# Moving the experts' first layer away from the softmax's exponential in a slot-scheduled kernel

**Trace summary.** The page is one execution under the profiler, slowest core; times in us unless marked ns, Lnnn a source line. Parts: engine busy times, 40 slices in busy tenths (PEclk is TensorE's granted clock), DMA queues, the critical chain, the costliest instruction groups (busy, mean ns, idle before and its releaser), DMA issues.

```text
span 616.8 us, 15682 instructions
## 1 busy us (share of the span) xinstructions
PE 522.3 (85%) x5315; PEld 404.9 (66%) x5315; DVE 331.1 (54%) x1728; ACT 240.8 (39%) x1312; POOL 190.2 (31%) x499
## 2 busy tenths in 40 slices
PE   6668699869978999799969996998979779878882
PEld 6244286457847885588558955796458667757772
DVE  2883345466546565566556654666455444443437
ACT  1111223224553364526462446244352434443344
POOL 0426645143523443243414251425124111100000
PEclk9957755555795569556965597557655555555558
DMA  7600000000000000000000000000000000000001
GB/s 236 202 1 1 2 1 2 1 2 2 2 3 1 2 2 3 2 2 0 0 0 0 0 0 0 0 1 2 2 1 2 3 1 2 3 1 2 2 0 36
DMA packets 8086, 8.00 MB, mean 13 GB/s; under 512 B 1751, under 2 KB 6492, under 8 KB 8028
## 3 DMA queue, kind: packets, MB, share of 16 engines
q1 hardware_dynamic: 8028, 7.26, 3.8%
HBM read 6.74 MB, written 0.52 MB: 12 GB/s over the span
## 4 chain that ended last, share of the span: by engine, by line
PE 59%; DVE 19%; ACT 10%; issue 6%; POOL 2%; DMA 2%; SPq 1%; DVEq 0%; ACTq 0%; POOLq 0%
PE gates_bank L521 8%; PE y_bank L564 8%; PE k_bank L466 7%; PE k_bank L489 6%; PE gates_bank L525 4%; PE k_bank L446 4%; DVE cell L1002 3%; PE h_bank L552 3%; PE y_bank L552 3%; ACT cell_bank L690 3%; DVE cell_prod L999 3%; PE gates_bank L505 3%; ACT cell L677 3%; DVE h_hi L1006 2%; PE q_bank L453 2%
## 5 line engine op out<-in xcount | busy, mean ns | idle before, releaser
L521 PEld LDWEIGHTS gates_bank<-h_hi,wl_parts 128*128 128x128 f16 x2040 | 93.7, 109 | 62.7 <-DVE h_hi L1006 55.2
L765 POOL TENSOR_TENSOR r_lo<-r_full,r_hi 128x4 f16<-128x4 f32 x256 | 52.0, 203 | 237.1 <-ACT r_full L668 236.7
L999 DVE SCALAR_TENSOR_TENSOR cell_prod<-cell 128x8 f32<-128x8 f32 x256 | 46.7, 183 | 145.6 <-ACT cell L677 143.4
L521 PE MATMUL gates_bank<-h_hi,wl_parts 128*128 128x4 f16 x2040 | 97.0, 169 | 27.2 <-DVE h_hi L1006 26.2
L677 ACT ACTIVATE cell<-gates_bank 128x16 f32<-128x16 f32 x256 | 47.2, 185 | 138.2 <-PE gates_bank L525 134.1
L564 PE MATMUL y_bank<-gel,fw_s 128*128 128x128 f32 x280 | 86.3, 448 | 0.7 <-ACT gel L650 0.2
L690 ACT ACTIVATE cell_bank<-cell 128x4 f32<-128x4 f32 x256 | 45.4, 177 | 87.6 <-DVE cell L1002 87.4
L1006 DVE SCALAR_TENSOR_TENSOR h_hi<-cell,cell_bank 128x4 f16<-128x4 f32 x256 | 40.4, 158 | 63.7 <-ACT cell_bank L690 63.7
L717 POOL TENSOR_TENSOR prod<-q_s,kd_s 128x384 f32<-128x384 f32 x64 | 64.0, 1003 | 25.7 <-ACT q_s L638 15.8
L564 PEld LDWEIGHTS y_bank<-gel,fw_s 128*128 128x128 f32 x280 | 68.3, 325 | 5.2 <-ACT y_all L660 1.6
L552 PE MATMUL y_bank<-x,fw_s 128*128 128x128 f32 x160 | 47.3, 390 | 22.1 <-ACT gel L650 21.8
(11 more groups left out here) (183 smaller groups left out, 929.3 us busy)
## 6 DMA issues: line engine op xcount, KB each, us to landing
fw_s<-in_fw SPq DMA_DIRECT2D x10, 256.0 KB
x_in<-in_xT SPq DMA_DIRECT2D x1, 512.0 KB, 3.5
wk_s<-in_wk SPq DMA_DIRECT2D x1, 512.0 KB, 4.3
wv_s<-in_wv SPq DMA_DIRECT2D x1, 512.0 KB, 5.9
wq_s<-in_wq SPq DMA_DIRECT2D x1, 512.0 KB, 5.6
spread_f<-in_spread SPq DMA_DIRECT2D x1, 512.0 KB
wo_s<-in_wo SPq DMA_DIRECT2D x1, 512.0 KB, 6.3
out_y<-acc SPq DMA_DIRECT2D x1, 448.0 KB, 3.3
```

Of the source, the lines that this page charges most:

```text
L521: pe.matmul(gates_ps[half][:, gate, col, :], wl_parts[:, part, gate * P:(gate + 1) * P], h_hi[:], start=False, stop=False, skip_group_chec ...
L999: dve.scalar_tensor_tensor(cell_prod[:], cell[:, 0:2, :], 1.0, cell[:, 3:5, :], ALU.add, ALU.mult).then_inc(cell_prod_ready, 1)
```

**Timings so far.**

| | before |
|---|---|
| median of 3 runs | 615.97 us |
| profiled execution: its own time | 618.61 us |
| profiled execution: span | 616.8 us |
| TensorE matmul busy | 522.3 us (85%) |
| VectorE busy | 331.1 us (54%) |
| ScalarE busy | 240.8 us (39%) |
| mean granted TensorE clock | 0.632 |

**Reference program.**

```python
x = x + attention(x)     # 16 heads, softmax over 4 keys: one from cond, three neighbours
x = x + rnn(x)           # tanh recurrence over 256 steps
x = x + lstm(x)          # 256 steps
# experts: 4 gated and one shared, hidden size 512
for e in range(4):
    h = gelu(x @ ew1[e] + eb1[e]);  y = h @ ew2[e] + eb2[e]
    out = out + w_be[:, e][:, None, None] * mask[e][None, :, None] * y
shared = gelu(x @ sw1 + sb1) @ sw2 + sb2
x = x + out + shared
```

**Patch.** The counts for the iterations with an LSTM are new. Before, W1 took one unit in each of slots 0 to 9, one in slot 15 and three in each of slots 16 to 18, and W2 slots 19 to 31 with one or two each. Now W1 takes two units in each of slots 0 to 9, slots 10 to 15 take none, and W2 takes two in each of slots 16 to 19 and one in each of slots 20 to 31. Order and number of the units stay.

```diff
 BESIDE_LSTM = Experts([(layer, n) for layer in (W1, W2) for n in range(NET)],
-                      [1] * 10 + [0] * 5 + [1] + [3] * 3 + [2] * 5 + [1] * 2 + [2, 1, 1] * 2)
+                      [2] * 10 + [0] * 6 + [2] * 4 + [1] * 12)
```

**Outcome.** The edit saved 3.0% of the run time.

The changed kernel takes 596.06 us (median of 4 runs, 591.35 to 599.43) against 614.87 us for the kernel before (median of 4 runs, 612.91 to 627.19). The ratio is 0.9699, with a 95% interval of 0.9609 to 0.9789: about 3% faster. Every ratio in this document compares only the executions within 1.5% of the fastest one of their kernel, so it can differ from the ratio of the medians. The profiled execution took 599.43 us, with a span of 597.6 us against 616.8 us.

A forecast was written before the change was run, and what follows sets the result against it. Each slot was taken to last as long as the longer of the LSTM's loop and TensorE's filler work. About minus 5 us from five blocks and minus 10 us from the clock led to 601 us, range 584 to 617 us.

The forecast's parts named there:

- the largest term, 10 us from the clock: From slot 19 to slot 4: a shorter slot 18 stall keeps the clock up longer in some blocks, about minus 10 us.
- the places of the units: Slots 0 to 9, 16 to 18 and 20 to 29: about minus 1.1 us a block, minus 5 us over five blocks.
- The number of loads does not fall, and the second goes to slot 0: Second load moves to the next block's slot 0: slot 18 shrinks by 2.8 us, slot 0 grows by about 1.5 us.
- Slots 0 to 9 dearer by 3.5 us a block: Each gets one more hidden matmul pair, about 0.45 us at the halved clock, 0.25 us at full: plus 3.5 us.
- Slots 16-17 and the thinned slots 20 to 29 give back 3.3 us a block: These slots, where TensorE was taken to be full, give back about 3.3 us in a block.
- The way to the other side, 622 us: Slot 0's load idles TensorE, the clock falls, doubled units of slots 0 to 9 run at 0.50; about 622 us; slower 0.08.

**Why the prediction was right, and where it was not.**

The forecast was 601 us, faster, with a range of 584 to 617 us; 596.06 us was measured. The direction was right and the size near, but the largest term, 10 us from the clock, failed as it was put, and others were off in size. A slot is one step of the LSTM, an iteration has 32 of them, and five iterations have an exponential. The forecast gave the places of the units 5 us and the clock after slot 18 another 10 us. Measured over the five iterations, slots 0 and 16 to 31 gave 16.0 us, where about 23 us had been put down; the clock after slot 18 stayed down; and the added matmuls of slots 1 to 9 cost 2.4 us where about 17 us had been put down. That the sum came near is partly luck: the overpriced matmuls made up for these slots and for the gain from the clock that did not come.

**What the change gained from, the main cause.** In the kernel before, nine hidden matmuls with their GELUs stood three by three in slots 16 to 18, in the last of them behind two table loads. There TensorE waited 3.83 us for a GELU behind the loads, and the third GELU then waited for TensorE. The change moves them to slots 0 to 9. Over iterations 1 to 5 slot 18 lost 14.6 us and slots 16-17 3.1 us, against 8.5 us that slots 0 and 19 gained. With the first layer moved and the second left in place the kernel took 602.4 us against 615.6 us; the second layer spread evenly from slot 16 on brings the rest (slots 20-31 119.9 instead of 126.9 us). The name of the change, that no GELU follows the exponential, is not the cause: with one GELU left behind the exponential, and both loads in slot 18, the kernel took 600.6 us, as fast as without. With the exponential replaced by a tanh, so that no load was left, the move gained 23.9 us (606.3 to 582.5 us); slots 0 and 16 to 31 gave 13.5 us of it, and the rest lies in slots whose clock differed between the two.

**The number of loads does not fall, and the second goes to slot 0: right.** Both kernels have five loads for the exponentials of iterations 1 to 5 and five for the GELUs behind them; in the changed kernel the latter stand in slot 0 of iterations 2 to 6. Slot 18 was to lose 2.8 us and lost 2.91 us; slot 0 was to gain 1.5 us and gained 1.52 us (iteration 4). Not foreseen was slot 19, 0.47 us longer. The second load had covered GpSimd's first sum of the exponentials; now this sum (0.71 us) runs beside the first VectorE instruction of the LSTM's loop, which takes 0.72 instead of 0.17 us, so the cell tanh starts later and TensorE waits 1.5 us for the LSTM's new state.

The Trainium skill, ScalarE: Activation LUTs, section What ACT_TABLE_LOAD costs, gives 1283 ns for a load and about 1380 ns of drain with it. The load agrees: 1.28 us in every row here. The drain does not show: the cell tanh before the load ends at 371.93 us, the load runs from 371.94 to 373.22 us and the exponential starts at 373.24 us. The Trainium skill, ScalarE: Activation LUTs, section Table sets: the hidden batching unit, has exponential and tanh in one set; the timeline agrees, as the gate tanh follows the exponential with no load between.

**Slots 0 to 9 dearer by 3.5 us a block: too high.** Slots 1 to 9 took 84.4 instead of 82.0 us over five blocks, 0.5 us a block, though they hold nine more hidden matmuls. At clock 0.50 the price was real (slots 1-3 took 6.53 instead of 5.67 us). At clock 1.00 the second unit fitted into the LSTM loop's time (slots 5 to 7 of iteration 4 took 1.64 to 1.67 us, 1.60 us before), and the clock came up earlier: within slots 1 to 4 of iterations 1 to 5, against slots 4 to 6. In all traces together it was up by slot 4 in 25 of 25 such iterations where slots 0 to 4 hold two hidden matmuls each, and in 7 of 15 where they hold one.

**Slots 16-17 and the thinned slots 20 to 29 give back 3.3 us a block: somewhat too high.** They gave (3.1 + 6.8) / 5 = 2.0 us. The reason given, that TensorE is full there, holds for slots 20 to 29 (busy 10.84 of 11.07 us in slots 22-26) but not for slots 16-17 (2.86 of 3.91 us), where matmuls and GELUs waited for each other. Iterations 6 and 7, which have no exponential and which the sum left out, gave 2.9 us in all.

**The clock: the failed step.** The forecast took the stall of slot 18 for what drops the clock, and expected it to stay up past slot 18 in some blocks, worth 10 us. It never did. In the changed kernel the clock was down by the end of slot 17, before the exponential, in all five iterations. In the kernel before with no table loads it fell in slots 17 to 19 in iterations 1 to 4, with at most 1.03 us of idle time in any slot from 16 to 18. A gain from the clock came elsewhere: in iteration 5 the kernel before had lost it in slot 8, after slots 6 to 8 in each of which TensorE waited about 0.55 us for VectorE to read its keys and values, and slots 10-15 took 14.14 us; the changed kernel, with two hidden matmuls in each slot, held it, and they took 9.77 us, which is 4.4 us of the gain. Iteration 5 kept its clock in the four traces with two hidden matmuls in each of slots 0 to 8, and lost it or never had it in the four others; this is one traced execution of each kernel. Why the clock falls in slots 16 to 19 stays open.

That the places of the units decide, and not slot 18 alone, was tested from both sides. With the first layer's units thin, one in each of slots 0 to 13, slot 18 was 2.67 us long, and yet the time was 612.0 us against 614.6 us for the kernel before (ratio 0.99). With ten units packed into slots 0 to 4 and none in 5 to 9, and the rest as before, the clock fell in slot 7 of every block and the time rose to 625.9 us. The Trainium skill, TensorE: Matmul & The Clock Gate, section HAM oscillation — how this bites in real kernels, tells of long idle gaps of TensorE as what throttles it; here it was throttled also in stretches with 0.3 us of idle time in a slot and busy 4.26 of 4.90 us in the three slots up to the fall, so by these runs the absence of a long gap does not keep the clock. What exactly the chip counts is not settled by them.

**The way to the other side, 622 us, did not come.** The load in slot 0 does make slot 0 longer, but the clock is already at 0.50 there and the doubled units brought it up earlier than the single ones.

**What to carry to other kernels.**

Where engines run in order and filler is placed by slots, look for slots in which several pairs of matmul and activation queue behind each other: moving nine units out of three short slots gained 13.2 us, taking out all ten table loads 9.3 us. Move filler into slots where TensorE already has large matmuls, and spread the rest evenly; then read the clock by slots, since whether it held was worth 4.4 us in six slots of one iteration. A table load cost about as much wherever it stood: the two of an iteration 2.8 us together in slot 18 and 2.5 us parted (iteration 4). That parting pays where each load meets slack that the other does not is a guess these runs do not test. And look at what a load covers: here it hid a GpSimd sum that otherwise slowed the critical loop by 0.5 us.

**What was not expected of the hardware.**

TensorE's granted clock fell from 1.00 to 0.50 with hardly any idle time: in slot 7 of iterations 1 to 5 where slots 5 to 9 held no hidden matmuls (TensorE idle for 0.3 us in a slot of iterations 1 to 4), and in slots 16 or 17 of the changed kernel. It stayed at 0.50 through slots 20 to 31 of every iteration and kernel, where TensorE was busy 10.84 of 11.07 us in slots 22-26 of the kernel before. In iteration 0, where all kernels do the same work, it came up in five of the eight traces (in slots 9 to 13), and iteration 0 took 56.8 to 59.6 us in these and 61.0 us in the others. Executions of one kernel differ with it: those of the changed kernel go from 591.35 us at a mean clock of 0.671 to 599.43 us at 0.643.

The LSTM's small product on VectorE (128x8) took 0.72 us when it started together with GpSimd's sum of 16x256 (0.71 us), in all five iterations of the changed kernel, and 0.17 us where no such sum ran. In the changed kernel without loads, where the two overlapped only in part, it took 0.33 to 0.38 us.
